# Carrying a token's own data beside its row through an expert-routing kernel

## The edit

Rows of `xe` become 272 wide instead of 256. `route` scatters the raw rows, not the normalised ones, with four more things in the extra columns: the token's number, the scale and the shift of its normalisation, and its eight logits less their maximum; it has four buffers for this instead of two. `experts` reads these rows, normalises them on GpSimd, works out the probability from the logits, multiplies it onto the result, adds the raw row, and scatters the finished rows by the token's number into a last part of `xe`. `combine` reads that part in order, turns it and stores it; GpSimd has no part in it any more, and `x1` is loaded only where a value was not finite. Beside this, `taps_t` lies in DRAM by strips of three block rows, so that what a strip loads is contiguous, and `deform` waits for and reloads its values by single block rows of a strip instead of by whole strips. The clearing of `xe` in the first stage covers 46080 rows of 272 instead of 40960 of 256.

```diff
+STRIP = 3
+ROWW = 272
+NUMBER, SCALE, SHIFT, LOGITS = 256, 257, 258, 260
...
-                        sp.dma_start(taps_t[n, h, :, :, N * c:N * (c + 1)], KB[:, c % 2, :, h]).then_inc(ks_st[c % 2], 16)
+                        for base, size, at, k in strip_pieces(c):
+                            dst = taps_t[n, h, P * PARTS * base:P * PARTS * (base + size)].rearrange(
+                                "(p r w) -> p r w", r=PARTS, w=size)[:, :, N * c + at - base:N * c + at - base + k]
+                            sp.dma_start(dst, KB[:, c % 2, :, h, at:at + k]).then_inc(ks_st[c % 2], 16)
...
+            def load_values(n, s, i):
+
+                by = strips[s][i]
+                for bx in range(NBX):
+                    patch = v_blk[n, by, BW * bx:BW * bx + RW].rearrange("x r c -> (x r) c")
+                    sp.dma_start(V[:, s % 2, NBX * i + bx], patch).then_inc(v_in[s % 2][i], 16)
+
+            for s in range(2):
+                for i in range(len(strips[s])):
+                    load_values(0, s, i)
...
+                        for i in range(len(strips[(s + 2) % NS])):
+                            sp.wait_ge(d_mm, n * ROWS + row_at(s, KC - 1, min(i, len(strips[s]) - 1)) + 1)
+                            sp.sem_inc(passed, 1)
+                            load_values(n + (s + 2) // NS, (s + 2) % NS, i)
...
-                act.dma_start(KT[:, u % 2].rearrange("p g y w -> p g (y w)")[:, :, :size],
-                              parts[n, h, :TR, :, c0:c0 + size]).then_inc(kt_in[u % 2], 16)
+                rows = taps_t[n, h, P * PARTS * c0:P * PARTS * (c0 + size)].rearrange("(g q w) -> g q w", g=GH, w=size)
+                for g in range(GH):
+                    act.dma_start(KT[:, u % 2, g].rearrange("p y w -> p (y w)")[:, :size], rows[g, :TR]) \
+                        .then_inc(kt_in[u % 2], 16)
...
-                if h == 0 and i == 0:
-                    pe.wait_ge(v_in[s % 2], n * V_IMG[s % 2] + 16 * NBX * sum(len(strips[k]) for k in range(s % 2, s + 1, 2)))
+                if h == 0:
+                    pe.wait_ge(v_in[s % 2][i], n * values_in(s % 2, i, NS) + values_in(s % 2, i, s + 1))
...
@@ route @@
-        XT = sb("XT", [P, 2, NT, C])
+        XT = sb("XT", [P, SLOTS, NT, ROWW])
...
+                    act.wait_ge(st_done, n * (NT * NCH) + NT * (c + 1))
+                    act.wait_ge(sc_st[c % SLOTS], scattered(n, c))
+                    nc.scalar.activation(XT[:, c % SLOTS, :, :C], psT[:, c % 2].rearrange("p a b c -> p (a b) c"),
+                                         ACT.Copy).then_inc(xt_done, 1)
                     act.wait_ge(mv_done, n * (NT * NCH) + NT * (c + 1))
                     nc.scalar.activation(STD[:], MV[:, :, 1], ACT.Sqrt, bias=eps[:]).then_inc(std_done, 1)
-                    act.wait_ge(nb_done, n * NCH + c + 1)
-                    act.wait_ge(sc_st[c % 2], n * (16 * NT * NCH // 2) + 16 * NT * (c // 2))
-                    for t in range(NT):
-                        nc.scalar.activation(XT[:, c % 2, t], psT[:, c % 2, t // 2, t % 2], ACT.Identity,
-                                             bias=NB[:, c % 2, t:t + 1], scale=RS[:, c % 2, t:t + 1]) \
-                            .then_inc(xt_done, 1)
-            act.wait_ge(fin, 2)
-            nc.scalar.activation(LALL[:], LALL[:], ACT.Exp).then_inc(fin_act, 1)
...
+                V.reciprocal(XT[:, c % SLOTS, :, SCALE], STD[:]).then_inc(rs_done, 1)
                 dve.wait_ge(rs_done, n * NCH + c + 1)
-                V.scalar_tensor_tensor(NB[:, c % 2], MV[:, :, 0], -1.0, RS[:, c % 2], ALU.mult, ALU.mult) \
-                    .then_inc(nb_done, 1)
+                V.scalar_tensor_tensor(XT[:, c % SLOTS, :, SHIFT], MV[:, :, 0], -1.0, XT[:, c % SLOTS, :, SCALE],
+                                       ALU.mult, ALU.mult)
...
-                V.tensor_copy(LALL[:, tiles], LT[:])
                 step(V.tensor_reduce(MX[:], LT[:], AX.X, ALU.max))
 
+                V.tensor_tensor(XT[:, c % SLOTS, :, LOGITS:LOGITS + E], LT[:], per(MX[:], NT), ALU.subtract)
...
+                V.tensor_copy(XT[:, c % SLOTS, :, NUMBER], own[:, tiles])
+                V.tensor_tensor(IDX[:, c % SLOTS], ROW[:], own[:, tiles], ALU.add).then_inc(idx_done, 1)
...
-            last(V.tensor_tensor(OHALL[:], OHALL[:], over(first, NTOK), ALU.mult))
-            last(V.tensor_reduce(own[:], OHALL[:], AX.X, ALU.add))
-            last(V.scalar_tensor_tensor(own[:], own[:], float(TM), PALL[:], ALU.mult, ALU.add))
-            last(V.tensor_scalar(PALL[:], PALL[:], float(CAP), None, ALU.is_lt))
-            last(V.tensor_tensor(yrow[:], own[:], PALL[:], ALU.mult))
-            dve.wait_ge(fin_act, 1)
-            last(V.tensor_reduce(W1[:], LALL[:], AX.X, ALU.add))
-            last(V.reciprocal(W1[:], W1[:]))
-            last(V.tensor_tensor(wgt[:], W1[:], PALL[:], ALU.mult))
...
@@ experts @@
+            def normalise(j, s, i):
+                pool.wait_ge(x_in[s], i * 16 + 16)
+                pool.wait_ge(t_mm, j)
+                pool.sem_inc(passed, 1)
+                for t in range(NT):
+                    last = nc.gpsimd.tensor_scalar(XN[:, t], XR[:, s, t, :C], XR[:, s, t, SCALE:SCALE + 1],
+                                                   XR[:, s, t, SHIFT:SHIFT + 1], ALU.mult, ALU.add)
+                last.then_inc(xn_done, 1)
+
+            def keep_rows(j, s):
+
+                nc.gpsimd.tensor_copy(Y[:, s, :, :C], XR[:, s, :, :C]).then_inc(copied, 1)
+
+            def weigh(j, s):
+
+                pool.wait_ge(y_biased, j + 1)
+                pool.wait_ge(wgt_done, j + 1)
+                pool.sem_inc(passed, 1)
+                for t in range(NT):
+                    last = nc.gpsimd.tensor_scalar(YW[:, t], YW[:, t], WGT[:, s, t:t + 1], None, ALU.mult)
+                last.then_inc(y_scaled, 1)
+
+            def scatter(j, s):
+
+                pool.wait_ge(y_out, j + 2)
+                pool.wait_ge(id_done, j + 1)
+                pool.sem_inc(passed, 1)
+                for t in range(NT):
+                    pool.indirect_dma_start(
+                        out=xe, out_offset=bass.IndirectOffsetOnAxis(ap=ID[:, s, t:t + 1], axis=0),
+                        in_=Y[:, s, t], in_offset=None).then_inc(y_st[s], 16)
...
-                pool.wait_ge(y_out, j + 1)
-                pool.dma_start(ye[bass.ds(j * TM, TM), :].rearrange("(t p) c -> p t c", p=P), Y[:, s]) \
-                    .then_inc(y_st[s], 16)
+                if not last:
+                    normalise(j + 1, 1 - s, i + s)
+                weigh(j - 1, 1 - s)
+                scatter(j - 1, 1 - s)
+                if not last:
+                    pool.wait_ge(y_st[1 - s], i * (16 * NT) + 16 * NT)
+                    pool.sem_inc(passed, 1)
+                    keep_rows(j + 1, 1 - s)
                 add_sum(j)
...
+                pe.wait_ge(xn_done, j + 1)
                 pe.wait_ge(x_low, j)
                 for h in range(KC):
                     for t in range(NT):
                         last = nc.tensor.transpose(psT[:, h, P * t:P * (t + 1)],
-                                                   XR[:, s, t, P * h:P * (h + 1)], ident[:])
+                                                   XN[:, t, P * h:P * (h + 1)], ident[:])
...
+            def absolute(j):
+                act.wait_ge(y_scaled, j + 1)
                 act.wait_ge(sum_done, j)
-                nc.scalar.activation(ABS[:], Y[:, s], ACT.Abs, accum_out=ASUM[:]).then_inc(abs_out, 1)
+                nc.scalar.activation(ABS[:], YW[:], ACT.Abs, accum_out=ASUM[:]).then_inc(abs_out, 1)
+
+            def exponents(j, s, i):
+
+                act.wait_ge(x_in[s], i * 16 + 16)
+                act.wait_ge(wgt_done, j)
+                nc.scalar.activation(EW[:, s], XR[:, s, :, LOGITS:LOGITS + E], ACT.Exp).then_inc(exp_done, 1)
...
+            def addresses(j, s, i):
+
+                dve.wait_ge(x_in[s], i * 16 + 16)
+                dve.wait_ge(y_st[s], (i + s) * (16 * NT))
+                dve.wait_ge(id_done, j)
+                nc.vector.tensor_scalar(EMPTY[:], XR[:, s, :, NUMBER], 0.5, None, ALU.is_lt).then_inc(empty, 1)
+                dve.wait_ge(exp_done, j + 1)
+                dve.wait_ge(y_scaled, j)
+                dve.sem_inc(passed, 1)
+                nc.vector.tensor_reduce(WSUM[:], EW[:, s], AX.X, ALU.add).then_inc(exp_sum, 1)
+                dve.wait_ge(empty, 2 * j + 1)
+                nc.vector.tensor_tensor(EMPTY[:], EMPTY[:], trash[:, s], ALU.mult).then_inc(empty, 1)
+                dve.wait_ge(exp_sum, j + 1)
+                nc.vector.reciprocal(WGT[:, s], WSUM[:]).then_inc(wgt_done, 1)
+                dve.wait_ge(empty, 2 * j + 2)
+                nc.vector.tensor_tensor(ID[:, s], EMPTY[:], XR[:, s, :, NUMBER], ALU.add).then_inc(id_done, 1)
+
+            def add_rows(j, s):
+
+                dve.wait_ge(y_scaled, j + 2)
+                dve.wait_ge(copied, j + 1)
```

(146 more changed lines are left out.)

197 lines of the change are left out of this document (86 added, 111 removed).

## The program it belongs to

```python
x = x + _L0_conv_ref(_ln_c(x), ...)            # deformable convolution, 8 groups, 9 taps
t = _to_tokens(x)                              # 32768 tokens of 256
t = t + _L0_ffn_ref(_ln_t(t), ...)
x = _from_tokens(t, x)                         # back to channels first

# _L0_ffn_ref(h): E = 8 experts, capacity C = 1.25 * T / E = 5120 rows, F = 1024
logits = x @ gate_w + gate_b
probs = softmax(logits); idx = argmax(probs); prb = probs[idx]
pos = position of the token among those of its expert;  kept = pos < C
hmid = relu(buf[e] @ w1[e] + b1[e]);  ybuf = hmid @ w2[e] + b2[e]
y = ybuf[idx, min(pos, C - 1)] * (prb * kept);  y = nan_to_num(y, 0, 1e4, -1e4)
```

## The kernel as it stood

| what | value |
| --- | --- |
| time, median of 3 runs | 4813.44 us (4802.49 to 4825.44) |
| the profiled execution: its own time, its span | 4821.38 us, 4819.8 us |
| busy: TensorE, VectorE, ScalarE, GpSimd | 3883.2, 2769.4, 2157.8, 1306.7 us |
| mean granted TensorE clock, as a share of 2.4 GHz | 0.829 |
| DMA moved | 815.38 MB, mean 169 GB/s |
| one GpSimd tensor_tensor, 128x864 fp32 (L343) | 1970 ns |
| scatter from `experts` by a plain DMA (L1457) | 71 x 512 KB, 4.4 us to landing |
| TensorE's waits put down to "issue" between 1450 and 2150 us (L809) | 106.1 us in 44 waits |

### One profiled run, no edit

How to read it: one execution, slowest core, us unless ns; L and a number is a source line. 1 busy time by engine, 2 the same in 40 slices (tenths; PEclk the granted TensorE clock), 3 DMA queues, 4 the chain that set the end, 5 groups by cost and what they waited for, 6 DMA issues and landing times. The chain is left out here.

```text
span 4819.8 us, 96678 instructions
## 1 busy us (share of the span) xinstructions
PE 3883.2 (81%) x33202; PEld 3242.4 (67%) x33202; DVE 2769.4 (57%) x5709; ACT 2157.8 (45%) x3576; POOL 1306.7 (27%) x1237
## 2 busy tenths in 40 slices
PE   7898899897538787787776599999999999996233
PEld 5666666665336555565666589999999999995222
DVE  1799999999724333334666755555555555553222
ACT  2355455554312222221222266666666666664222
POOL 0255455555521111111554400000000000002565
PEclk7999999999757777777555599999999999997555
DMA  4566666664268888885444353444444444444787
GB/s 126 148 182 178 185 189 186 180 184 149 72 168 231 222 227 222 240 224 150 140 139 135 122 174 136 143 156 137 137 154 145 136 146 153 136 141 138 242 251 243
DMA packets 546189, 815.38 MB, mean 169 GB/s; under 512 B 53969, under 2 KB 401758, under 8 KB 540350
## 3 DMA queue, kind: packets, MB, share of 16 engines
q1 hardware_dynamic: 446462, 518.24, 36.5%
q0 software_dynamic: 54000, 171.49, 10.6%
q10 hardware_dynamic: 45408, 121.58, 8.3%
HBM read 491.39 MB, written 319.75 MB: 168 GB/s over the span
## 5 line engine op out<-in xcount | busy, mean ns | idle before, releaser
L1567 DVE TENSOR_TENSOR h_split<-HM,h_split 128x512 fp32r<-128x512 f32 x568 | 386.8, 691 | 481.3 <-ACT h_split L1532 481.3
L1470 PE MATMUL psY<-w_split,h_split 128*128 128x256 f32 x2272 | 634.1, 279 | 0.0
L1550 ACT ACTIVATE HM<-psH,b_sb 128x512 f32<-128x512 f32 x568 | 390.6, 688 | 533.5 <-PE psH L1472 533.5
L1471 PE MATMUL psY<-w_split,h_split 128*128 128x256 f32 x2272 | 628.0, 276 | 0.0
L1472 PE MATMUL psY<-w_split,h_split 128*128 128x256 f32 x2272 | 627.8, 276 | 0.0
L458 DVE SCALAR_TENSOR_TENSOR psF<-XL,dw_sb,psF 128x512 f32<-128x512 f32 x768 | 546.6, 747 | 15.8 <-PE psF L420 14.6
L1457 POOL DMA_DIRECT2D ye<-Y x71 | 54.1, 762 | 1564.5 <-DVE Y L1594 1519.6
L1470 PE MATMUL psH<-x_split,w_split 128*128 128x512 f32 x1136 | 442.0, 389 | 8.6 <-DVE w_split L1567 8.6
L1472 PE MATMUL psH<-x_split,w_split 128*128 128x512 f32 x1136 | 448.2, 395 | 0.0
L1471 PE MATMUL psH<-x_split,w_split 128*128 128x512 f32 x1136 | 445.8, 392 | 0.0
L1471 PEld LDWEIGHTS psY<-w_split,h_split 128*128 128x128 f32 x2272 | 426.9, 188 | 0.0
(11 more groups left out here) (177 smaller groups left out, 7946.5 us busy)
## 6 DMA issues: line engine op xcount, KB each, us to landing
w_sb<-in_w SPq DMA_DIRECT2D x142, 1024.0 KB, 8.1
V<-v_blk SPq DMA_DIRECT2D x704, 120.0 KB, 5.2
taps_t<-KB SPq DMA_DIRECT2D x128, 384.0 KB, 3.4
xe<-zero ACTq DMA_DIRECT2D x40, 1024.0 KB
p_XR<-xe SPq DMA_DIRECT2D x71, 512.0 KB, 4.3
ye<-Y POOLq DMA_DIRECT2D x71, 512.0 KB, 4.4
X<-in_x SPq DMA_DIRECT2D x64, 512.0 KB, 5.3
XC<-x SPq DMA_DIRECT2D x64, 512.0 KB, 4.1
```

Of the source, the lines that this page charges most:

```text
L1470: nc.tensor.matmul(out, a[0], b[0], start=start, stop=False)
L1471: nc.tensor.matmul(out, a[0], b[1], start=False, stop=False)
L1550: nc.scalar.activation(HM[:, m % HB], psH[:, m % 2], ACT.Relu, bias=B1[:, s, m:m + 1]) \
L1567: return nc.vector.tensor_tensor(part, whole, high, ALU.subtract)
```

## A guess before measuring

Stages run one behind the other, so gains add; DMA bounds the last stage, TensorE the experts. 4813 - 145 (last stage) - 95 (routing) + 15 (experts) - 40 (sampling) gives about 4550 us, range 4440 to 4670.

## Measured

The kernel now needs 5.5% less time.

The changed kernel takes 4542.73 us (median; 4541.07 to 4549.95) against 4811.26 us before (4802.49 to 4825.44). The ratio is 0.9447, with a 95% interval of 0.9422 to 0.9472: 5.5% faster. The profiled execution of the changed kernel spans 4541.9 us against 4819.8 us.

What follows compares the result with a forecast made beforehand.

Steps and rivals of the forecast that it cites:

- The last stage: Last stage: without gather, scaling and load of x1, 285 us instead of 430 us, bound by DMA; 145 us less.
- the routing: Routing: four buffers save 80 us and the vanished tail an estimated 15 us; 95 us less together.
- the sampling: Sampling: finer gating starts loads of values and taps earlier, shortening some unexplained TensorE waits; 40 us less.
- the experts: Experts: new GpSimd and VectorE work hides behind TensorE; only first normalising and last scatter show, 15 us more.
- the forecast's stretch: Last stage before the change: 430 us with DMA 0.75 busy at 236 GB/s and TensorE working 136 us.
- TensorE's transposes: Last stage: eight transposes of 427 ns for 64 chunks need 219 us at the low clock, so DMA bounds it.
- the loop of copies that wait for scatters: Routing: four buffers end ScalarE's 188 us wait for scatters; a chunk falls from 7.7 to about 6.4 us, 80 us less.
- the vanished work at the end: Routing: the tail that works out weights and places for all tokens goes, an estimated 15 us.
- The forecast for a chunk: Routing: TensorE's 5.3 us at clock 0.50 and VectorE's chain are left, about 6.4 us for a chunk.
- the way in which the time might have ended on the slower side: Experts: VectorE, waiting for late weighed rows, holds TensorE 5 us in each of 71 tiles, 355 us more; slower 0.04.
- the first normalising and the last scatter: Experts: the only new work that does not hide behind TensorE, 15 us more.
- TensorE's waits without a visible releaser: Sampling: some unexplained TensorE waits should be loads of values and taps, started earlier by finer gating; 40 us less.

## Looking back

### Why the prediction was right

The time, 4542.7 us, came 7 us from the forecast of 4550 and lies in its range. That closeness is luck: every term missed, three on one side and one on the other. The last stage gave 194 us instead of 145, the routing 68 instead of 95, the sampling 56 instead of 40, and the experts cost 40 instead of 15.

**The main cause.** The kernel became faster mostly because its last stage no longer gathers rows through GpSimd: that stage fell from 397 to 204 us, 194 of the 278 us between the two profiled spans. Before, GpSimd issued 256 gathers there, 945 ns each and 0.30 us between them, 320 us in all. It also stood 77 us in seven waits of 10 to 12.5 us, one at each change of image, for indices that VectorE made only after the last chunk of the image before. With the gathers alone put back into the changed kernel, and their indices ready ahead, the stage took 321 us and the kernel 4683.1 us: 118 of the 194 us are the pace of the gathers. The other 76 us are read from the trace: they match the seven waits, but no run took those alone out. The bytes of x1 were not what the old stage waited for: with its loads put back (and four buffers for them instead of two) the stage took 260 us, 137 less than before with as many bytes, and the kernel 4612.3 us.

**The last stage: right that the gathers go, wrong on size and limit.** The forecast took this stage as 430 us long and said that DMA bounds the new one: two thirds of the bytes would pass at the old 236 to 260 GB/s, so that it would take 285 us. It took 204. The 430 us begin in the last tile of the experts; from its first transpose the old stage took 397. The step that failed reads a rate from the old stage as a limit. What the old stage waited for was GpSimd, as above, and DMA was 0.75 busy in the forecast's stretch. Without the gathers the same memory moved 327 GB/s, and 385 GB/s with x1 loaded too. The share of busy DMA beside the rate would have warned: 236 GB/s at 0.75 leaves room for 315, an estimate. But a high share is no limit either. The changed stage shows 0.96 at 327 GB/s while SyncE, which issues its loads, stands 126 of the 202 us: it waits for VectorE to free one of two buffers of x1, for a load that is then skipped. In the run with x1 loaded into four buffers that wait was 0.6 us. At 385 GB/s the 66 MB of the changed stage would take 172 us, an estimate; no run has four buffers without the loads. The forecast also said that TensorE's transposes need 219 us at the low clock. That adds up the durations of instructions which overlap: TensorE was busy 126 us with them before and 118 us in the changed stage. The Trainium skill, in "DMA: Bandwidth & Descriptors", section "Where 436 GB/s comes from", gives about 358 GB/s as the memory's limit for one core, half of a stack's 716; the 327 GB/s of the changed kernel lie under that, the 385 GB/s with x1 loaded lie above it and do not agree with it.

**The routing: right mechanism, 68 us instead of 95.** The forecast said that four buffers break the loop of copies that wait for scatters, 80 us, and that the vanished work at the end gives 15 more. The old kernel with four buffers and nothing else took 446 us in this stage, against 505: 59 us are the buffers, and a chunk took 6.48 us there. All the rest of the change, raw rows and the vanished tail together, gives 8 us (446 to 438). The forecast for a chunk was good: 6.4 us, measured 6.45. What was mis-sized is what it was taken from: 7.7 us came from a stretch in the middle, but over all 64 chunks the old kernel took 7.4, so the chunks give 61 us instead of 80. The tail, which works out weights and places for all tokens and was put at 15 us, gives 6: from the last count to the experts' first transpose it is 23 us instead of 30.

**What the buffers meant was more than forecast.** With two buffers for the routed rows in the changed kernel the routing takes 657 us, 152 more than before the change. In the new order the copy of a chunk, which waits for the scatter, stands ahead of the root of the variance on ScalarE, and VectorE waited 245 us for that root. The new form of the row is worse than the old one until it has the buffers.

**The experts: right that the new work hides, wrong that only the ends would show.** Forecast: 15 us. Measured: 40. GpSimd's 13 us in a tile (forecast: 11) and VectorE's additions do hide, as the forecast said: in the stage's steady part VectorE has no wait for the weighed rows, so the way in which the time might have ended on the slower side did not occur. But at a granted clock of 1.00 (the 2.4 GHz level) and without a wait, TensorE's 128x512 products started every 0.2333 us instead of every 0.2289. The pace is the same in stretches of a tile where GpSimd does nothing, which speaks against contention with it. With the same work and the splits, weights and hidden rows back at their old SBUF addresses the pace was 0.2287 us, the stage 1653.7 us and the kernel 4519.4 us. So 36 of the 40 us are a cost of addresses: the change took 2 KB of tables in each partition out ahead of these buffers and put new buffers between them. Four us are left for what the forecast put at 15, the first normalising and the last scatter. The Trainium skill, in "TensorE: Matmul & The Clock Gate", section "Wait — 56ns, not 53.3ns?", gives 215.7 ns for back-to-back products of 512 columns at the full clock; the runs here show 229 and 233 ns.

**The sampling: right side, wrong reason.** The forecast put 40 us on loads of values and taps that the finer gating starts earlier, which would shorten TensorE's waits without a visible releaser. The stage became 56 us shorter between the two profiled executions. Over all runs the two kernels with the old sampling took 888 and 879 us and the five with the whole change 832 to 852, so the gain is 41 us on average, the forecast's size. The reason is another. With the values loaded by whole strips again the stage stayed short (826 us), and the waits meant add up to 128 us before and 131 us after. What else the change does in this stage is the taps that lie contiguous by strips and come in four loads instead of one; by elimination the gain belongs to them. That was argued and not run: the old layout was not put back by itself. The tables' place in SBUF is not the reason: with it padded again the stage took 840 us. In the profile TensorE's busy time fell from 679 to 640 us for the same 15040 instructions, at a granted clock of 0.80 instead of 0.75, and DMA rose from 219 to 234 GB/s.

### What to carry to other kernels

A transfer rate read in a stage is no limit by itself, neither at a DMA share of 0.75 (236 GB/s) nor at 0.96 (327 GB/s): look first at what the engine that issues the transfers waits for. Where an indirect DMA through GpSimd feeds the stage, count its issues and the stops between loops, and let the producer scatter beside work that hides it, so that the reader can load plainly. A load that is skipped still costs its wait for a buffer. When a buffer takes in more values that other engines write, ask who now waits for it to come free, and give it the buffers before judging the rest. After a change of buffers, compare the pace of unchanged products at the same clock: a new address alone can cost more than the new work.

### What the runs showed of the hardware that was not expected

TensorE's pace depends on where the buffers of the stage lie in SBUF: the same products at the same granted clock of 1.00 started every 0.2287 us at the old addresses and every 0.2333 us at the new ones, 2% apart, and this moved the kernel from 4542.7 to 4519.4 us. Which of the moved buffers matters, and by which rule, is open.

The last stage moved 66.07 MB at 327 GB/s and, with a third stream of transfers and two more buffers for it, 99.66 MB at 385 GB/s, so 16 DMA engines shown as 0.96 busy were not at their highest rate. With 256 gathers of 128 rows, and the same stores beside them, the stage moved 214 GB/s on average at a DMA share of 0.66; a gather took GpSimd 945 ns and the next began 0.30 us later.
